# Decays of the selective scan in PSUM, scanned per 128-channel chunk, in a decoder layer on eight cores

**Profile.** The page is one execution under the profiler, slowest core; times in us unless marked ns, Lnnn a source line. Parts: engine busy times, 40 slices in busy tenths (PEclk is TensorE's granted clock), DMA queues, the critical chain, the costliest instruction groups (busy, mean ns, idle before and its releaser), DMA issues.

```text
span 244.4 us, 2725 instructions; the slowest of 8 cores (240.4 to 244.4 us)
## 1 busy us (share of the span) xinstructions
PE 202.7 (83%) x922; PEld 138.1 (57%) x922; DVE 202.5 (83%) x213; ACT 134.5 (55%) x264; POOL 141.0 (58%) x57
## 2 busy tenths in 40 slices
PE   7798989389685799949969999984398979899980
PEld 7322534255473756745665774754385679767630
DVE  0195799999999999999999999999994458666654
ACT  2375954752793552853664574375442787299320
POOL 1001695569969996999999999999400112000002
PEclk9999689958999555785875555795557799999997
DMA  6997593010130012021025000040005999700002
GB/s 150 293 262 252 77 299 142 19 69 0 43 43 22 23 43 43 0 43 46 1 80 178 21 27 0 0 151 20 0 0 157 268 322 347 284 0 4 0 1 86
DMA packets 6270, 23.33 MB, mean 95 GB/s; under 512 B 848, under 2 KB 1232, under 8 KB 4464
## 3 DMA queue, kind: packets, MB, share of 16 engines
q1 hardware_dynamic: 5504, 19.88, 27.5%
q10 hardware_dynamic: 752, 3.28, 4.4%
HBM read 22.60 MB, written 0.56 MB: 95 GB/s over the span
## 4 chain that ended last, share of the span: by engine, by line
PE 30%; POOL 25%; issue 20%; DVE 15%; ACT 5%; DMA 3%; POOLq 0%; DVEq 0%; ACTq 0%
POOL b_x L346 21%; PE bank L1085 6%; PE bank L1097 5%; PE bank L1106 5%; DVE h L695 4%; DVE h L632 4%; PE bank L1038 3%; DMA ctx_delta<-inT_dram 3%; POOL rs L352 2%; PE bank L946 2%; PE bank L996 2%; PE bank L978 2%; POOL nm L354 2%; DVE b_x L654 1%; DVE ctx_delta L660 1%
## 5 line engine op out<-in xcount | busy, mean ns | idle before, releaser
L346 POOL TENSOR_TENSOR b_x<-u,b_row 128x1024 f32<-128x1024 f32 x30 | 116.1, 3905 | 12.2 <-DVE h L695 7.0
L695 DVE TENSOR_TENSOR_SCAN h<-d_a,b_x 128x1024 f32<-128x1024 f32 x32 | 101.6, 3214 | 0.5 <-ACT d_a L466 0.5
L1106 PE MATMUL bank<-ones 128*128 128x128 f32 x164 | 27.6, 320 | 21.3 <-DVE acc L706 20.0
L466 ACT ACTIVATE d_a<-ctx_delta,a_neg 128x511 f32<-128x511 f32 x64 | 41.1, 728 | 4.3 <-issue 3.5
L1106 PEld LDWEIGHTS bank<-ones 128*128 128x128 f32 x164 | 24.4, 224 | 30.4 <-DVE acc L706 24.9
L474 ACT ACTIVATE probs<-bank,neg_max 128x128 f32<-128x128 f32 x64 | 18.3, 371 | 38.6 <-DVE neg_max L713 38.6
L1050 PE MATMUL bank<-ident,h 128*128 128x128 f32 x128 | 25.0, 361 | 0.0
L706 DVE SCALAR_TENSOR_TENSOR acc<-bank,c_cols,acc 128x512 f32<-128x512 f32 x32 | 22.3, 736 | 3.1 <-PE bank L1050 3.1
L996 PE MATMUL bank<-xT_k,qT 32*128 32x256 f32 x64 | 24.6, 518 | 0.0
L1019 PEld LDWEIGHTS bank<-v_aug,pT 128*128 128x128 f32 x128 | 22.4, 264 | 0.2 <-issue 0.2
L1050 PEld LDWEIGHTS bank<-ident,h 128*128 128x128 f32 x128 | 22.5, 195 | 0.0
(11 more groups left out here) (136 smaller groups left out, 286.6 us busy)
## 6 DMA issues: line engine op xcount, KB each, us to landing
w_raw<-w_dram SPq DMA_DIRECT2D x5, 1024.0 KB, 10.2
b_row<-b_scratch SPq DMA_DIRECT2D x16, 256.0 KB, 3.4
w_raw<-w_dram ACTq DMA_DIRECT2D x2, 1024.0 KB, 5.6
ctx_delta<-w_dram SPq DMA_DIRECT2D x2, 1024.0 KB, 10.4
u<-w_dram SPq DMA_DIRECT2D x2, 1024.0 KB, 11.8
xT_k<-xT_dram SPq DMA_DIRECT2D x1, 1024.0 KB, 11.8
x<-x_dram SPq DMA_DIRECT2D x1, 1024.0 KB, 17.5
xT_k<-w_dram SPq DMA_DIRECT2D x1, 1024.0 KB, 16.2
```

Of the source, the lines that this page charges most:

```text
L346: nc.gpsimd.tensor_tensor(b_x[:, n % 2, halves(i)], u[:, halves(i)], b_row[:, n % BROWS].unsqueeze(1).to_broadcast([P, EH, S]), ALU.mult)\
L466: last = nc.scalar.activation(da[:, n % 2, c, 1:S], delta[:, c, 1:S], ACT.Exp, scale=a_neg[:, c, n:n + 1])
L695: nc.vector.tensor_tensor_scan(flat(h[:, n % 2, halves(i)]), flat(da[:, n % 2, halves(i)]), flat(b_x[:, n % 2, halves(i)]), 0.0, ALU.mult, ...
L1106: mm(to[:, 0:P], ones[:], ones[:], start=True, stop=True)
```

**Starting point.**

- time, median of 3 runs: 248.4 us (248.23 to 248.92)
- span of the profiled execution, slowest core: 244.4 us (cores 240.4 to 244.4)
- PE busy: 202.7 us, 83%
- PEld busy: 138.1 us, 57%
- DVE busy: 202.5 us, 83%
- ACT busy: 134.5 us, 55%
- POOL busy: 141.0 us, 58%
- chain that ended last: PE 30%, POOL 25%, issue 20%, DVE 15%, ACT 5%, DMA 3%
- DVE in the 32 scans (L695): 101.6 us busy, mean 3214 ns
- POOL in 30 input products (L346): 116.1 us busy, mean 3905 ns
- largest line of that chain: POOL b_x L346, 21%

**Reference program.**

```python
x = layernorm(x + windowed_attention(x))            # 4 windows of 128, 16 heads of 16, bias by distance
# selective scan over 512 positions, 512 channels (e), 16 states (n)
delta = softplus(dt_proj_w @ dt_lo + dt_proj_b)
def step(state, xs):
    d_t, B_t, C_t, u_t = xs
    dA = jnp.exp(d_t[..., None] * A)
    state = state * dA + (d_t * u_t)[..., None] * B_t[:, None, :]
    return state, jnp.einsum('ben,bn->be', state, C_t)
y = (ys + D * u) * silu(x)                          # x is the output of the first layernorm
x = layernorm(x + y)
# feed-forward with quantised rows and sign weights, 512 -> 2048 -> 512
x = layernorm(x + ffn(x))
```

**Patch.** The decays go to three PSUM banks in rotation, one bank per chunk of 128 channels and 512 columns, without the zero column; a scan is one chunk. The loop over states becomes a loop over 64 chunk slots and four more. A unit of attention starts every third slot from slot 2, its values follow three slots later, and a window's output and residual in fixed slots behind, so that the last residual is in slot 55. Scores and transposed probabilities of a unit share one bank, and the transposed states have one bank instead of two. One sign of a weight chunk is taken every second slot. The SBUF room of the decays holds two more staged weight parts, so that four parts are loaded early and four reloaded among the rows of B.

```diff
-SCAN_STAGES = 2
-
-STAGE = [0, 1, 0, 1, 0, 2, 3, 4, 1, 0, 2, 3]
+
+STAGE = [0, 1, 2, 3, 0, 1, 2, 3, 0, 1, 4, 5]
 STAGES = max(STAGE) + 1
+EARLY = 4
+RELOAD_AFTER = {8: 4, 10: 5, 12: 6, 14: 7}
...
-STEPS = DS + 4
+CHUNKS = DS * EC
+SLOTS = CHUNKS + 4
+DA_BANKS = 3
+FIRST_UNIT, UNIT_EVERY = 2, 3
 
 WARM_UP = 11
 WARM_STATE = 1
-WARM_GATE, WARM_QUANT = 10, 45
-UNIT_STEP = [max(0, a - 1) for a in range(UNITS)]
-FIRST_SIGN = 5
-SIGNS_AFTER, SIGNS_GATE = 2, 14
+WARM_QUANT = 45
+FIRST_SIGN, SIGN_EVERY = 2, 2
+SIGNS_GATE = 14
 DVE_INPUTS = [(0, 0), (0, 1)]
 
 
-def units_of(step):
-    return [a for a in range(UNITS) if UNIT_STEP[a] == step]
-
-
-def window_step(w):
-
-    return UNIT_STEP[GROUPS * w + GROUPS - 1]
+def max_slot(a):
+    return FIRST_UNIT + UNIT_EVERY * a
+
+
+def value_slot(a):
+    return max_slot(a) + 3
+
+
+def window_slot(w):
+
+    return value_slot(GROUPS * w + GROUPS - 1)
+
+
+def residual_slot(w):
+    return window_slot(w) + 5
...
-        w_raw = sb("w_raw", [P, SCAN_STAGES, KC * FQ])
-        w_stage = [w_raw[:, i] for i in range(SCAN_STAGES)] + [ctx_delta[:], u[:].rearrange("p c l -> p (c l)"), xT_k[:]]
+        w_raw = sb("w_raw", [P, 2, KC * FQ])
+        w_stage = [w_raw[:, 0], w_raw[:, 1], d_a[:, 0:EC * S], d_a[:, EC * S:2 * EC * S], xT_k[:], ctx_delta[:]]
...
-        bank_q = bank[0:2]
-        bank_k = bank[2:4]
-        bank_v = bank[4:6]
-        bank_state = bank[0:2]
-        bank_score = bank[2:4]
-        bank_pT = bank[4:6]
+        bank_q = (bank[3], bank[4])
+        bank_k = (bank[5], bank[3])
+        bank_v = (bank[4], bank[5])
+        bank_da = bank[0:DA_BANKS]
+        bank_state = bank[3]
+        bank_unit = bank[4:6]
         bank_val = bank[6]
-        bank_out = [bank[7]] * (TT - 1) + [bank[4]]
-        bank_z = bank[2:4]
-        bank_xq = bank[4:6]
+        bank_out = bank[7]
+        bank_last = bank[1]
+        bank_z = bank[4:6]
+        bank_xq = bank[2:4]
...
+        def state_bank(n, i):
+            return bank_last if (n, i) == (DS - 1, OT - 1) else bank_state
...
+            def weights(k):
+
+                if STAGE_USE[k]:
+                    sp.wait_ge(sgn_done, max(m for m in range(k) if STAGE[m] == STAGE[k]) + 1)
+                sp.dma_start(w_stage[STAGE[k]], w_in[k]).then_inc(w_ld[STAGE[k]], 16)
+
             sp.wait_ge(dbl_done, 1)
             sp.dma_start(scratch, x_dbl[DR:DR + DS, :]).then_inc(rows_out, 16)
             sp.wait_ge(rows_out, 16)
             for n in range(BROWS):
                 spread(n)
-            for k in range(SCAN_STAGES):
-                sp.dma_start(w_stage[STAGE[k]], w_in[k]).then_inc(w_ld[STAGE[k]], 16)
+            for c in range(EC):
+                sp.wait_ge(conv_step[c], DC - 1)
+            for k in range(EARLY):
+                weights(k)
             for n in range(BROWS, DS):
                 spread(n)
-            for k in range(2 * SCAN_STAGES, WU):
-                if STAGE_USE[k]:
-
-                    sp.wait_ge(sgn_done, max(m for m in range(k) if STAGE[m] == STAGE[k]) + 1)
-                elif STAGE[k] == SCAN_STAGES:
-                    sp.wait_ge(da_done, 2 * DS)
-                elif STAGE[k] == SCAN_STAGES + 1:
-                    sp.wait_ge(bx_done, len(POOL_INPUTS))
-                else:
-                    sp.wait_ge(score_mm, UNITS)
-                sp.dma_start(w_stage[STAGE[k]], w_in[k]).then_inc(w_ld[STAGE[k]], 16)
+                if n in RELOAD_AFTER:
+                    weights(RELOAD_AFTER[n])
+            for k in (8, 9):
+                weights(k)
+            sp.wait_ge(score_mm, UNITS)
+            weights(10)
+            sp.wait_ge(da_done, CHUNKS)
+            weights(11)
...
-                    pool.wait_ge(h_done, 2 * (n - 2) + i + 1)
+                    pool.wait_ge(h_done, EC * (n - 2) + EH * (i + 1))
...
-            for n in range(DS):
-                for i in range(2):
-                    if (n, i) in POOL_INPUTS:
-                        inputs(n, i)
-                for w in range(TT):
-                    if ROOT1_STEP(w) == n:
-                        root1(w)
-            for w in range(TT):
-                if ROOT1_STEP(w) >= DS:
-                    root1(w)
+            rooted = 0
+            for n, i in POOL_INPUTS:
+                if rooted < TT and EC * (n - 2) + EH * (i + 1) > residual_slot(rooted) + 2:
+                    root1(rooted)
+                    rooted += 1
+                inputs(n, i)
+            for w in range(rooted, TT):
+                root1(w)
...
-            def decay(n, i):
-
+            def decay(k):
+
+                n, c = divmod(k, EC)
                 if n == 0:
                     act.wait_ge(a_done, 2)
-                    act.wait_ge(delta_done, i + 1)
-                    act.wait_ge(dve_const, 1)
-                if n >= 2:
-                    act.wait_ge(h_done, 2 * (n - 2) + i + 1)
-                for c in range(i * EH, (i + 1) * EH):
-                    last = nc.scalar.activation(da[:, n % 2, c, 1:S], delta[:, c, 1:S], ACT.Exp, scale=a_neg[:, c, n:n + 1])
-                last.then_inc(da_done, 1)
+                    act.wait_ge(delta_done, c // EH + 1)
+                if k >= DA_BANKS:
+                    act.wait_ge(h_done, k - DA_BANKS + 1)
+                nc.scalar.activation(bank_da[k % DA_BANKS][:], delta[:, c], ACT.Exp, scale=a_neg[:, c, n:n + 1])\
+                    .then_inc(da_done, 1)
...
-            for n in range(STEPS):
-                if 0 < n < DS - 1:
-                    for i in range(2):
-                        decay(n + 1, i)
+            for s in range(CHUNKS - DA_BANKS):
+                decay(s + DA_BANKS)
+                for a in range(UNITS):
+                    if max_slot(a) == s:
+                        softmax_exp(a)
+                    if max_slot(a) + 1 == s:
+                        probs_out(a)
                 for w in range(TT):
-                    if CONTEXT_STEP(w) + 1 == n:
+                    if window_slot(w) + 2 == s:
                         context_out(w)
-                for a in units_of(n - 1):
-                    probs_out(a)
-                for a in units_of(n):
-                    softmax_exp(a)
-                for w in range(TT):
-                    if NORM1_STEP(w) == n:
+                    if residual_slot(w) + 2 == s:
                         norm1(w)
-                if n == CONTEXT_STEP(TT - 1) + 1:
-
-                    nc.scalar.activation(silu_seed[:], neg_half[:, 0:1], ACT.Silu)
-                if FIRST_SIGN <= n:
-                    next_signs(1 if n < DS else SIGNS_AFTER)
+                if FIRST_SIGN <= s and (s - FIRST_SIGN) % SIGN_EVERY == 0:
+                    next_signs(1)
+            nc.scalar.activation(silu_seed[:], neg_half[:, 0:1], ACT.Silu)
...
-            def scan(n, i):
-                dve.wait_ge(da_done, 2 * n + i + 1)
-                if (n, i) in POOL_INPUTS:
-                    dve.wait_ge(bx_done, POOL_INPUTS.index((n, i)) + 1)
-                else:
-                    dve.wait_ge(dbx_done, DVE_INPUTS.index((n, i)) + 1)
-                if n >= 2:
+            def scan(k):
+                n, c = divmod(k, EC)
+                i = c // EH
+                dve.wait_ge(da_done, k + 1)
+                if c % EH == 0:
+                    if (n, i) in POOL_INPUTS:
+                        dve.wait_ge(bx_done, POOL_INPUTS.index((n, i)) + 1)
+                    else:
+                        dve.wait_ge(dbx_done, DVE_INPUTS.index((n, i)) + 1)
+                if n >= 2 and c == 0:
                     dve.wait_ge(state_Td, OT * (n - 1))
-                nc.vector.tensor_tensor_scan(flat(h[:, n % 2, halves(i)]), flat(da[:, n % 2, halves(i)]),
-                                             flat(b_x[:, n % 2, halves(i)]), 0.0, ALU.mult, ALU.add).then_inc(h_done, 1)
+                nc.vector.tensor_tensor_scan(h[:, n % 2, c], bank_da[k % DA_BANKS][:], b_x[:, n % 2, c], 0.0, ALU.mult, ALU.add)\
+                    .then_inc(h_done, 1)
...
-                nc.vector.scalar_tensor_tensor(acc[:, i], bank_state[i][:], c_cols[:, i, n:n + 1], acc[:, i],
+                nc.vector.scalar_tensor_tensor(acc[:, i], state_bank(n, i)[:], c_cols[:, i, n:n + 1], acc[:, i],
...
+                dve.wait_ge(sgn_done, 8)
...
-            for n in range(STEPS):
-                if 2 <= n < DS:
-                    for i in range(2):
-                        scan(n, i)
-                if n == 0:
-                    for i in range(2):
-                        scan(0, i)
+            for s in range(SLOTS):
+                if s < CHUNKS:
+                    scan(s)
+                if s == 1:
                     dve.wait_ge(row_ld, 32)
                     for i in range(OT):
                         skip_in(i)
-                    row_max(0)
-
-                    for i in range(2):
-                        scan(1, i)
-                for a in units_of(n):
-                    if a > 0:
```

(157 more changed lines are left out.)

27 lines of the change are left out of this document (3 added, 24 removed).

**After the run.** The kernel now needs 0.89% less time.

The changed kernel takes 245.7 us (median of 20, 244.3 to 248.0) against 248.6 us before on the same chips (median of 20); the ratio is 0.9911, with a 95% interval of 0.9887 to 0.9934. The change makes the kernel some 0.9% faster, 2 to 3 us, where 25 us were forecast. The span of the profiled execution is 243.0 us on its slowest core, core 5. In that execution the cores of one die, core 5 among them, were 1.5% slower than the others; core 3 of the quicker die, with a clock of 0.63 and TensorE busy for 101.2 us in the stretch from 52 to 160 us, shows the same picture.

The account below looks back on a forecast made before the run. The prediction took VectorE and GpSimd, taking turns at SBUF in the scan stage, to bound the kernel. From 248.4 us it took 14 for the stage and 12 for the tail, giving 222, put at 223 us, range 214 to 236.

Parts of the forecast that it names:

- The contention: Scan stage: VectorE and GpSimd take turns at SBUF; with decays in PSUM, half-length scans take an estimated 1.2 us each.
- VectorE's work: Scan stage: 77 us of scans, 33 us of other work and about 4 us of last-window sums make 114 us.
- The tail: Between last scan and gate product: the last window's attention moves under the scans, some 4 us stay, 12 us gained.
- The allowance for TensorE: Scan stage: TensorE gets a third more attention per state, and its delays add 7 us.
- TensorE held at its lower clock, about 240 us: Whole kernel: alternative in which TensorE stays at its lower clock, giving about 240 us; no chance of its own was stated.

**Why the prediction was wrong.**

The forecast was 223 us, a gain of 25; the kernel took 245.7 us against 248.6, ratio 0.9911. The direction was right, the size was off by a factor of more than eight. One term of the sum carries the miss, the 7 us allowed for TensorE.

**Main cause.** Once VectorE and GpSimd no longer held each other up, TensorE's queue set the pace of the scan stage: its work at a granted clock of about 0.6, and the order in which it took that work. The forecast allowed 7 us for TensorE beyond VectorE's own work; it was 35 us (147.3 us of stage around 112.2 us of VectorE work, with TensorE busy for 129.3). The change also packs a unit of attention into every three scans of 128 channels where there had been one for four.

This shows the clock as a cause. With four bf16 filler matmuls of 512 columns per state in place of one float32 filler of 128, so more work for TensorE and no other edit, the granted clock between 52 and 160 us rose from 0.61 (0.61 to 0.75 over the cores) to 0.81 (0.81 to 0.86), and the changed kernel came to 236.6 us (ratio 0.960 against 0.991); leaving the one filler out gave 244.2 us, so its removal doesn't explain the gain. The same fillers in the kernel before raised the clock over the cores from 0.63-0.69 to 0.76-0.86 and left the time at 247.9 us (ratio 0.999, 0.995 to 1.002). So a higher clock was worth nothing before the change and some 8 us after it.

The cores of one execution say the same. After the change the first and last scan start 137.3 us apart at a clock of 0.75 and 143.3 us at 0.63; before it they start 133.3 us apart at 0.61 and 133.2 at 0.69. The clock itself did not fall with the change (mean over the cores about 0.66 before and after); the low clock began to cost.

**The contention: right.** The forecast read the scans' 2258 to 4472 ns, beside accumulations from PSUM that kept to 720 to 750, as two engines taking turns at SBUF. With the decays in PSUM a scan of 512 columns takes 1211 ns (1.2 were estimated) and GpSimd's product 2404 instead of 4372. With one operand put back into SBUF the changed kernel took 259.1 us, 13 to 14 more, so that is what reading the decays from PSUM is worth in it. The Trainium skill, "SBUF — State Buffer", section "Who interferes with whom", says that a VectorE instruction with two SBUF inputs contends with a GpSimd instruction that reads SBUF, and that one with at most one SBUF input, outside the 2-port performance modes, does not; the traces agree: 3416 ns at most for a scan with two, 1217 with one.

**VectorE's work: right.** The sum gave 114 us, the trace has 112.2.

**The tail: right.** The last window's attention moved under the scans; from the last scan to the gate product it is 3.4 us instead of 16.2, against 4 forecast. The 45.8 us behind it are unchanged.

**The allowance for TensorE: the step that failed.** The forecast took TensorE's 110.6 busy us of 135.4, at clock 0.69, as leaving room for the attention that was to move in from behind the last scan, and put its cost at 7 us of delays. Two things were wrong with that. From 50 to 195 us, which takes in the attention behind, the kernel before has TensorE busy for 121 us on that core, its waits not counted:

```profile
50.00:195.00 145.00, 121.24 (x511) 87.54 (x509) 137.90 (x108) 78.53 (x172) 118.31 (x34) 0.68 0.19 51
```

All of it was to fit into the 121 us (114 and 7) that the forecast gave the stage. And that core was the kindest of the eight to TensorE: the others have it busy for 112.2 to 119.8 us of the same 135.4, at 0.61 to 0.67. In the changed kernel TensorE is busy for 129.3 us of the stage, at 0.61, and the waits come on top. The forecast's alternative "TensorE held at its lower clock, about 240 us" named the right engine, but it lay outside the stated range and 6 us too low. The waits show the turn: between 60 and 190 us TensorE waited 20.0 us for VectorE's accumulations before and 9.2 after, and VectorE waited 3.1 us for TensorE before and 30.9 after (18.4 for scores, 12.5 for the attention's output).

**What TensorE's time depends on.** It isn't the amount of work alone. With one bias matmul of three, half of the value matmuls and no filler the changed kernel came only to 238.6 us, as its clock fell from 0.61 to 0.56. The Trainium skill, "TensorE: Matmul & The Clock Gate", section "What's actually happening", says that the default state is throttled and that activity releases the throttle. By that rule less work can mean a lower clock and more a higher one, and the three runs agree (0.56, 0.61 and 0.81); so does the kernel before, with 0.59 to 0.64 after the same cuts, 0.63 to 0.69 as it stood and 0.76 to 0.86 with the dense fillers. The busy share of the records doesn't tell the clock: it was 86%, 94% and 89% in the three runs. A row to keep beside it: from 55 to 70 us TensorE shows no gap in the records of the changed kernel and stands at 0.50.

**Order.** The other part of the miss is that the queues wait for each other. With scores issued two slots earlier, before the wait for the exponentials of the last unit, the kernel took 237.3 us, 8 us less, with the clock over the cores (0.65 to 0.75) about as it was. Order and dense fillers together gave 228.0 us, which is 18 of the 23 us that the forecast missed.

**What stays open.** Cutting each scan to half its columns, which took 34 us of work from VectorE, gained 12 to 19 us over four runs, and bringing the contention back lost 13 to 14; by the estimate made ahead of these runs, a stage set by TensorE alone would have shown 3 to 10. Cutting some 38 us of TensorE's work gained only 7 to 8, which a stage paced by hand-overs between the engines would also show. VectorE's work is thus not fully hidden. With the halved scans the clock was also higher (0.72); how much of their gain is order and how much clock wasn't separated. The last 5 us to the forecast weren't traced either.

**What to carry to other kernels.**

When a change frees the engine that sets the pace, price the next engine by its work at the clock that it has, not by its present idle time, and do it on every core: 110.6 us busy of 135.4 at 0.69 on the core of the page, and up to 119.8 on another, plus the attention that moves in, was no slack. Where the next one is TensorE at its lower clock, try denser filler matmuls in the line of its work; they gained 8 to 9 us where the stage waited for TensorE, and nothing where VectorE and GpSimd set the pace. Fillers worth nothing in one version of a kernel were worth 8 us in the next, so they have to be tried again after the limit moves.

**What the runs showed of the hardware.**

- TensorE stood at a granted clock of 0.50 through 15 us of records without a gap (5.00 of each 5.00 us busy). Over the 108 us from 52 to 160, sparse fillers, one float32 matmul of 128 columns ahead of each state, made no difference on the slowest core (0.61 with, 0.62 without); four bf16 ones of 512 columns gave 0.81.
- Cores that run the same program differ in it: from 52 to 160 us of one execution of the changed kernel the granted clock lay between 0.61 (386 matmuls done) and 0.75 (414).
- Which engine paid when both worked from SBUF differed: in the kernel before, with scans of 1024 columns, both did (scans 3214 ns in the mean against 2258 at best, GpSimd's product 4372 ns in the median against 2380 at best); with scans of 512 columns and both operands in SBUF the product kept to 2402 ns and VectorE paid alone, with scans of up to 3416 ns. What decides it was not tested.
